# Second layer of a two-layer language tower: a new order of maxima, exponentials, logits and stack loads

**Profile.** How to read it: one execution, slowest core, us unless ns; L and a number is a source line. 1 busy time by engine, 2 the same in 40 slices (tenths; PEclk the granted TensorE clock), 3 DMA queues, 4 the chain that set the end, 5 groups by cost and what they waited for, 6 DMA issues and landing times. The chain is left out here.

```text
span 1946.1 us, 41542 instructions
## 1 busy us (share of the span) xinstructions
PE 1680.1 (86%) x15606; PEld 1488.9 (77%) x15606; DVE 1276.4 (66%) x3680; ACT 1083.3 (56%) x2718; POOL 515.8 (27%) x1047
## 2 busy tenths in 40 slices
PE   6667775399999999999999999999946889888976
PEld 5655553289999999999999999999935777777764
DVE  2346776456677667766776677667645687777763
ACT  1037676257666767576656675667622445444443
POOL 0156575112222322222222222223211111111100
PEclk7677787589999999999999999999967999999997
DMA  4026678633303330333033302330004334443340
GB/s 144 2 74 196 186 216 239 190 89 88 82 10 89 88 89 7 85 88 89 5 86 88 89 18 74 88 73 3 2 1 131 106 119 127 143 133 114 122 131 18
DMA packets 100279, 180.92 MB, mean 93 GB/s; under 512 B 16421, under 2 KB 78501, under 8 KB 92165
## 3 DMA queue, kind: packets, MB, share of 16 engines
q1 hardware_dynamic: 97774, 174.72, 32.0%
q10 hardware_dynamic: 2304, 3.54, 0.6%
HBM read 112.55 MB, written 78.25 MB: 98 GB/s over the span
## 5 line engine op out<-in xcount | busy, mean ns | idle before, releaser
L848 POOL TENSOR_TENSOR ya<-ey,e 128x32 f32<-128x32 f32 x768 | 284.6, 382 | 767.5 <-ACT e L890 762.4
L1130 PE MATMUL ps<-ey 128*128 128x144 f32 x3072 | 415.5, 289 | 3.0 <-DVE ey L994 2.8
L1130 PEld LDWEIGHTS ps<-ey 128*128 128x128 f32 x3072 | 388.2, 190 | 13.1 <-DVE ey L994 12.5
L890 ACT ACTIVATE e<-ps 128x288 f32<-128x288 f32 x768 | 296.3, 419 | 147.0 <-PE ps L1130 113.5
L1154 PE MATMUL ps<-gu,e 128*128 128x144 f32 x2560 | 346.6, 289 | 0.4 <-DVE gu L982 0.4
L1154 PEld LDWEIGHTS ps<-gu,e 128*128 128x128 f32 x2560 | 322.7, 190 | 10.0 <-issue 9.1
L903 ACT ACTIVATE ey<-ps 128x288 f32<-128x288 f32 x640 | 247.8, 410 | 99.0 <-PE ps L1154 69.6
L982 DVE SCALAR_TENSOR_TENSOR gu<-ey,e 128x256 f32<-128x256 f32 x640 | 270.7, 423 | 0.0
L994 DVE SCALAR_TENSOR_TENSOR ey<-ey,ya 128x32 f32<-128x32 f32 x640 | 115.6, 190 | 187.6 <-ACT ey L903 170.0
L979 DVE SCALAR_TENSOR_TENSOR gu<-e,ey 128x32 f32<-128x32 f32 x768 | 159.4, 212 | 81.2 <-ACT e L890 77.0
L1439 PE MATMUL ps<-mask,identb 128*128 128x256 bf16 x512 | 144.2, 282 | 42.6 <-DVE nmax L1344 16.4
(11 more groups left out here) (175 smaller groups left out, 3101.2 us busy)
## 6 DMA issues: line engine op xcount, KB each, us to landing
k_scratch<-k SPq DMA_DIRECT2D x16, 1024.0 KB, 5.5
k2n<-k_scratch SPq DMA_DIRECT2D x16, 1024.0 KB, 11.6
qstk<-tok_parts SPq DMA_DIRECT2D x16, 768.0 KB, 5.5
kstk<-tok_parts SPq DMA_DIRECT2D x16, 768.0 KB, 8.3
tok_parts<-partsb SPq DMA_DIRECT2D x32, 384.0 KB, 2.6
tok_parts<-tok_parts SPq DMA_DIRECT2D x32, 256.0 KB, 6.9
tok_parts<-partsb SPq DMA_DIRECT2D x32, 256.0 KB, 2.9
tok_parts<-partsa SPq DMA_DIRECT2D x16, 384.0 KB, 2.6
```

Source lines behind the costliest of these rows:

```text
L848: pool.tensor_tensor(ya[:, a], ey[:, a, :, P:EW], e2[:, a, :, P:EW], ALU.add).then_inc(ya_done, 1)
L890: act.activation(e2[:, a], prod(a)[:, :, 0:EW], ACT.Copy).then_inc(sq_act, 1)
L1130: last = pe.matmul(prod(a)[:, i, 0:EW], ey[:, a, i, 0:P], ey[:, a, i, :], start=True, stop=True)
```

**Timings so far.**

| what | us |
|---|---|
| time, median of 3 runs (1939.51 to 1944.44) | 1939.62 |
| the profiled execution's own time | 1947.92 |
| its span in the trace | 1946.1 |
| TensorE busy, whole span | 1680.1 (86%) |
| VectorE busy, whole span | 1276.4 (66%) |
| ScalarE busy, whole span | 1083.3 (56%) |
| from one step's first shift store to the next step's (1742.44 to 1769.57) | 27.13 |
| TensorE busy in the 28 us from 1732 to 1760, at full granted clock | 25.21 |
| VectorE busy in the same 28 us | 22.34 |

**Computes.**

```python
def _L1_attn_ref(x, Wq, bq, Wk, bk, Wv, bv):
    q = jnp.einsum('bse,hde->bshd', x, Wq) + bq
    k = jnp.einsum('bse,hde->bshd', x, Wk) + bk
    v = jnp.einsum('bse,hde->bshd', x, Wv) + bv
    mask = jnp.triu(jnp.full((s, s), -jnp.inf, dtype=x.dtype), k=1)
    scores = (jnp.einsum('bqhd,bkhd->bhqk', q, k) + mask) * inv_scale
    attn = jax.nn.softmax(scores, axis=-1)
    out = jnp.einsum('bhqk,bkhd->bqhd', attn, v)

h = h + _L0_ffn_ref(_layernorm(h, axis=-1), L0_ffn_weight)
h = h + _L1_attn_ref(_layernorm(h, axis=-1), ...)
h = h + _L1_ffn_ref(_layernorm(h, axis=-1), ...)
```

**Patch.** SyncE: the first half of the stack loads of batch b + 2 is issued ahead of the first shift rows of batch b + 1. ScalarE: the sixth exponential and the ternary layer's copy go ahead of the copy of the maxima. VectorE: the seventh maxima go ahead of the ternary layer's addition and the statistics, the eighth ahead of the scaling. TensorE: the transpose of the maxima moves behind the seventh transposed logits, and the seventh logits move up to stand right behind it.

```diff
@@ SyncE
-                        shift(b + 1, 0)
                         if has(c):
                             if has(b):
                                 sp.wait_ge(st_ps, b * PR + PR // 2)
                             sp.wait_ge(parts_stored, c * STORES + STORES)
                             load_half(c, 0)
+                        shift(b + 1, 0)
@@ ScalarE
                         copy_xT(b, 1)
+                        exponentials(b, 5)
+                        copy_yT("tern", b + 3)
                         copy_nrow(b + 1, 0)
-                        copy_yT("tern", b + 3)
-                        exponentials(b, 5)
                         exponentials(b, 6)
@@ VectorE
+                        maxima(b + 1, 6)
                         if has(b + 3):
 ...
                             statistics("attn", b + 3)
-                        maxima(b + 1, 6)
+                        maxima(b + 1, 7)
                         scale("attn", b + 3)
-                        maxima(b + 1, 7)
                         maxima_parts(b + 1, 1)
@@ TensorE
                         transposed_logits(b, 5)
-                        maxima_to_rows(b + 1, 0)
                         if has(b + 3):
 ...
                             features("tern", b + 3)
                         logits(b + 1, 5)
                         transposed_logits(b, 6)
+                        maxima_to_rows(b + 1, 0)
+                        logits(b + 1, 6)
                         if has(b + 3):
 ...
                             project_tokens(pe, 2, wt).then_inc(ffn_ps, 1)
                         weighted_values(b, 2)
-                        logits(b + 1, 6)
                         transposed_logits(b, 7)
                         logits(b + 1, 7)
```

**After the run.** The edit cost 2.8% of the run time.

The changed kernel takes 1995.88 us (median of 4 runs, 1991.38 to 1997.64) where the kernel before takes 1942.03 us in the same comparison: 1.0281 times as long, 95% interval 1.0257 to 1.0305, or 53.9 us slower.

The account below looks back on a forecast made before the run. TensorE was taken as the bound, with a second loop through the DMA queue: rows 1.4 us late less 0.5 us of closing pauses, 0.9 us a slot, some 12 us in 13 to 14 slots. Predicted 1950 us, between 1920 and 1974.

Parts of the forecast that it names:

- TensorE bounds the layer and three pauses of 1.14, 0.83 and 0.82 us stand in a step; the moves close most of them: TensorE, busy some nine tenths of each 27.1 us slot: pauses for row maxima, an exponential and a maximum should close.
- about 1 us was forecast: TensorE's seventh logits: a new wait of about 1 us for the sixth maxima, behind the key split on VectorE.
- By TensorE and VectorE alone a step gains 1.5 us, 20 us in all: TensorE and VectorE: a slot would lose 1.5 us, about 20 us over 13 to 14 slots.
- The gain is hidden by a loop through the DMA queue: DMA queue: key split, stores, stack loads, next slot's logits; shift rows behind the loads come late and hide the gain.
- A small transfer waits for what is queued ahead: DMA queue: the shift store needs about 4 us behind two stack loads, against 1.34 us on an idle queue.
- The rows come 1.4 us later than the transposed logits started: Next slot's first transposed logits: shift rows there near 1750.8, against a start at about 1749.4 before, 1.4 us later.
- 4 were forecast: DMA queue: about 4 us for the shift store queued behind two stack loads; its load takes 1.5 us more.
- 0.9 us a step, the sum: Each slot: rows 1.4 us late less 0.5 us of closing pauses make it 0.9 us longer.
- 0.5 us of pauses that close: TensorE, behind the wait for the shift rows: pauses that close there give back 0.5 us a slot.
- the forecast 12 us: Whole kernel: 0.9 us a slot over 13 to 14 slots, some 12 us slower.
- The strongest way to the other side: DMA queue: small store does not wait for loads, lands in about 1.4 us; slot shrinks 1.2 us, time about 1923 us.

**Why the prediction was right in direction and wrong in size.**

The main cause of the slowdown is the place of the shift rows' store in the one DMA queue. Put behind two stack loads of 384 KB each, this 8 KB store takes a median of 4.41 us instead of 2.29, and it is issued about 3 us later in the step (4.58 us after the first store of the key parts in one step, 1.60 before). The next step's first transposed logits need the rows, so TensorE pauses 3.6 to 6.9 us in each step, 64.0 us in the layer, and runs at a lowered clock after each pause. With the old order of the queue and all other moves kept, the kernel took 1943.88 us, the same as before; with the new order of the queue alone it took 1982.04 us.

- **TensorE bounds the layer and three pauses of 1.14, 0.83 and 0.82 us stand in a step; the moves close most of them: right.** After the change the pauses for the maxima's transpose and for the exponential are gone, and the seventh logits wait 0.92 us for a maximum, where about 1 us was forecast.
- **By TensorE and VectorE alone a step gains 1.5 us, 20 us in all: right.** The three pauses less a new wait of about 1 us, the terms that it names, would give 1.8 us. With the old queue order and the first half of the stack loads cut to one head of eight, the kernel took 1911.41 us against 1936.03 us for the kernel before with the same cut, and a step 25.5 us against 27.1. There a wait of 0.43 us for an exponential stands beside the one for a maximum.
- **The gain is hidden by a loop through the DMA queue: right.** The prediction named the shift rows as what hides it. It is not they alone: with the rows ahead of the loads again the loads themselves hide it, since the key stack is waited for by 1.6 us a step, and the time is that of before (1.0009 times, 95% interval 0.9980 to 1.0037).
- **A small transfer waits for what is queued ahead: right.** Issued nearly as late, but ahead of the loads, the shift store took a median of 1.38 us, against 4.41 us behind them. The Trainium skill, "DMA: Bandwidth & Descriptors", section "Queues, rings and completion order", says that transfers issued from one engine share that engine's rings, that each DMA engine consumes their descriptors in ring order, and that a completion count lands only after every earlier write of that DMA engine. The trace agrees: 4.41 us behind two loads, 1.38 us without them.
- **The rows come 1.4 us later than the transposed logits started: too small.** From the first key store to those logits it was 8.58 us before (1740.84 to 1749.42) and 10.77 us after (1675.40 to 1686.17) in a typical step, 2.2 us more. The store took 4.67 us there where 4 were forecast, and it left 0.2 us later than forecast.
- **0.9 us a step, the sum: this is the step that failed.** It set 1.4 us of late rows against 0.5 us of pauses that close, and took TensorE's work behind the pause at its old speed: the clock was a term at nothing. But the pause lowers the clock. In one step the granted clock (1.00 is 2.4 GHz, 0.50 is 1.2 GHz) was 0.59 over the 4 us behind a pause of 4.23 us, against 1.00 before. From the first transposed logits to the end of the fifth logits it took 15.6 us in most steps before, and 17.1 to 18.5 us in 13 steps after, 17.6 on average. Where matmuls of no use filled the pause, the clock stayed at 1.00, this stretch took 15.6 us again, so nothing of the 0.5 us shows in it either, and the kernel took 1965.60 us, 30 us less. So the forecast 12 us are, in the measurement, 54 us: by the run with the pause filled about 30 us of clock and about 24 us of rows that come late; read from the stretches, about 2 us a step each.
- **The strongest way to the other side, a store that does not wait for the loads and a time near 1923 us: did not happen.** No run shows what such a store would have brought. With the rows ahead of the loads again, the loads left 4.2 us after the first store of the key parts, against 3.7 us in the changed kernel, and the key stack was waited for by 1.6 us a step. An estimate from these three figures leaves about 1.1 us a step of that wait, so most of the gain would have been taken back even then.

The granted clock was 1.00 in the steady steps of before, and 0.50 to 0.59 over the 4 us behind a pause in the steps read. On this the Trainium skill, "TensorE: Matmul & The Clock Gate", "Part 1: The HAM clock gate", says that the clock gate has two levels, half rate and full, set by how busy the engine has been of late. The windows agree: a figure between 0.50 and 1.00 is a mix of both.

What stays open: whether the 25 us can be had with full loads, for example with the shift rows on another engine's queue; that wasn't tried. So it isn't shown either whether the store is held by its place in this queue or would be as slow beside the loads on any queue.

**What to carry to other kernels.**

Where one queue carries both bulk transfers and a small transfer that a later engine needs at once, look at what is issued ahead of the small one: here 8 KB behind 768 KB took 2 to 3 us longer to arrive and, with the later issue and the clock that the pause cost, made the kernel 54 us slower. Before reordering compute to close pauses, look whether a transfer lands just in time; here the key stack did, and with the rows in time it took back all of a gain of 25 us. When a change opens a new pause on TensorE, add the clock it costs behind the pause to the sum: here it cost about as much as the late rows themselves.

**What the runs showed of the hardware.**

In the kernel with only the queue's order changed, TensorE paused 1.79 us for the rows in a step that had three pauses of 0.82 to 1.14 us just before, and the 4 us behind that pause ran wholly at 0.50, which is 1.2 GHz:

```profile
1642.50:1646.50 4.00, 3.99 (x34) 2.71 (x35) 0.09 (x1) 1.20 (x2) 1.13 (x2) 0.50 0.84 236
1646.50:1650.00 3.50, 3.50 (x30) 3.28 (x28) 1.24 (x3) 1.55 (x3) 0.28 (x1) 0.66 0.00 1
```

The length of the pause alone did not decide. In the changed kernel with the pause filled, one step had a pause of 1.94 us right behind the 32 extra matmuls (3.67 us without a break), and the 4 us behind it (1553.34 to 1557.34 us) had 1.00.

So extra work shortened the time here: 32 useless matmuls in each step's pause made the changed kernel 30 us faster.
